# Pairs of maxima back to back, the last group projected by head, and the first pair of heads ahead of half the keys' products

## The chip, the core and the metric

The kernel runs on one core of a Trainium2 chip. Its engines work side by side, each through its own queue in order: TensorE multiplies matrices (a load of weights, then a matmul that streams columns past them into PSUM), VectorE and ScalarE work elementwise and read PSUM, GpSimd works elementwise in SBUF, and SyncE's queue issues DMAs. They wait for each other by semaphores that the kernel counts by hand. The metric is device time in microseconds (us) of one execution; lower is better.

## What is computed

One layer over 256 tokens of width 256 in three steps, each added to its input: cross-attention over a context of 4096 rows, a causal self-attention that subtracts a second softmax, and a mixture of experts.

```python
q = (layernorm(x) @ Wq.T)            # 16 heads of 64
k, v = ctx @ Wk.T, ctx @ Wv.T        # 4 groups of heads share one k, v of 64
x = x + concat(softmax(q @ k.T / 8) @ v) @ Wo.T
q, k1, k2, v = (layernorm(x) @ W.T for W in (awq, awk1, awk2, awv))   # 16 heads of 16
a = softmax(causal(q @ k1.T / 4)) - lam * softmax(causal(q @ k2.T / 4))
x = x + concat(a / sum(abs(a)) @ v) @ awo.T
x = x + routed_experts(layernorm(x)) + shared_mlp(layernorm(x))
```

## The kernel before

**Cross-attention** goes through four groups `g` of four heads. The 4 x 256 query columns of a group (`QCOLS`, 1024) are multiplied with 32 tiles of 128 keys; four tiles are a block `b`, eight blocks a group. In a block TensorE makes the scores of four tiles (`scores`, lines 1192 and 1193, a tile into `S[0]` or `S[1]` in turn), ScalarE takes their exponentials (`exps`, line 589, six buffers), and TensorE then adds the four weighted sums of values into `ACC[:, 0]` (`weighted`, line 1203). The sums of the exponentials are added by GpSimd (`pool_add`) and by VectorE (`vector_add`, into `ACC[:, 1]`).

The exponential needs each query's largest score ahead of time. So while group `g` is worked on, TensorE makes the products of group `g + 1` once more in 64 tiles, for their maxima alone, into the two banks of `MX`, and VectorE reduces them. A tile is made as a single (`fill_one`, line 1095, 128 rows: high and low parts of the keys) or two at once as a pair (`fill_pair`, line 1109, two matmuls of 64 rows on the two halves of the array; VectorE reduces both in one go, line 797). `PLANS` says for each block which places hold singles (first tuple) and pairs (second): places 1 to 8 stand behind each half tile of scores, 9 to 12 behind each weighted sum. Place 8 is between scores and weighted sums. A single waits until the tile two before it is reduced, a pair until all are.

At the end of a group TensorE multiplies the sums with ones (`sums`), so that each sum stands on every row, and the outputs are divided and projected (`project`). For groups 0 to 2 this lies beside the next group's work. For the last group it stands alone: VectorE inverts the sums in two halves (line 920) and multiplies each with its outputs (line 922), TensorE projects each half onto the others' in `MX` (line 1219), and VectorE adds `MX` to `xs` (`residual(1)`) and starts the norm. `idle` (line 1043) are matmuls without use that keep TensorE busy meanwhile.

**Hand-over.** SyncE asks for `w2` (4 MB) when the last weighted sum is done, for `sw1` when the last sums are there. ScalarE splits `w1` into a high and a low part in eight steps between the last exponential and the norm. Then TensorE makes queries, first keys and second keys in two halves of heads (`projected`, line 1274) and the values (line 1281). ScalarE takes their high parts out of PSUM (`q_part`, `k_part`), VectorE the rest (same names); three of each make the operands of the first eight heads, counted in `ak_ready`. ScalarE's queue holds copies of `w2` (`w2_high`) and of `sw1` between them.

**Self-attention** goes through eight pairs of heads `k`. Heads of the pairs 0 and 1 come from different halves of the products. For a pair TensorE makes the scores (`a_dots`, line 1305, which waits for three `ak_ready` more) and adds the mask (`a_masks`); VectorE takes the maxima (`maxima`, lines 962 and 964), ScalarE the exponentials with their sums (`a_exps`, line 676), VectorE the difference (`difference`), TensorE turns it and multiplies it with the values, which VectorE has copied (`v_part`, line 949).

Before the change the order of TensorE is: first halves of queries and both keys, second halves of queries and first keys, `a_dots(0)`, its masks, second half of second keys, values, `a_dots(1)`.

Of the kernel before, what the change touches and what calls it, by code (L numbers as in the profile page):

```python
# [61 lines left out]
PLANS = (((3, 4), (9, 11)), ((1, 2, 3, 4, 5, 6), (8,)), ((1, 2, 3, 4, 5, 6), (8, 10)), ((1, 2, 3, 4, 5, 6), (8,)),  # L62
         ((1, 2, 3, 4, 5, 6), (8, 10)), ((1, 2, 3, 4, 5, 6), (8,)), ((1, 2, 3, 4, 5, 6), (8, 10)), ((1, 2, 3, 4), ()))


def tiles_at(b):


    first = sum(len(one) + 2 * len(two) for one, two in PLANS[:b])
    one, two = PLANS[b]  # L70
    return [(p, first + n) for n, p in enumerate(one)], [(p, first + len(one) + 2 * n) for n, p in enumerate(two)]

# [28 lines left out]
def reduced(g):  # L101

    return FILLS * g


def build(nc, x, ctxT, wq, wk, wv, wo, awq, awk1, awk2, awv, awo, lam_in, signs_in, rw, rb, w1, b1, w2, b2, sw1, sb1, sw2, sb2, cw_dram, out):
    with ExitStack() as ctx:
# [144 lines left out]
        var_eps = sb("var_eps", [P, TT])  # L252
        minus_half = sb("minus_half", [P, TT])
# [54 lines left out]
        y_psum, res_sum = sem("y_psum"), sem("res_sum")  # L308

# [21 lines left out]
        def routed(p):  # L331


            bank = (S[1][:, 1], MX[:, 0], MX[:, 1])[p % FR]
            return bank[:, 0:TOK], bank[:, TOK:2 * TOK]

# [166 lines left out]
        def _(act):  # L503
# [136 lines left out]
            for k in range(W1_CHUNKS):  # L640
                split_high(w1_sb, w1h, k)
# [15 lines left out]
            q_part(0)  # L657
            act.wait_ge(w2_in, 16)
            for p in range(WR // 2):
                w2_high(p)  # L660
            k_part(0, 0)
            for p in range(WR // 2, WR):
                w2_high(p)
            k_part(0, 1)
            q_part(1)
            k_part(1, 0)
            act.wait_ge(sw_in[0], 16)
            for k in range(SW1_CHUNKS):
# [17 lines left out]
            for k in range(AH // 2 + 2):  # L686
# [7 lines left out]
                if k == 0:  # L694
                    k_part(1, 1)
                if k >= 2:
                    aT_copy(2 * k - 3)
                if k < AH // 2:
# [4 lines left out]
                    a_exps(2 * k + 1, 0)  # L703

# [25 lines left out]
        def _(dve):  # L730
# [61 lines left out]
            def reduce_pair(g, i):  # L792
# [3 lines left out]
                src = (MX, ACC)[i // 2 % 2] if g == 0 else MX  # L796
# [82 lines left out]
            for g in range(KV):  # L879
                for b in range(KT // 4):  # L880
# [14 lines left out]
                    for _, i in two[:1]:  # L895
                        reduce_pair(g + 1, i)
                    if g and g + 1 < KV and 2 <= b < 6:
# [7 lines left out]
                    for _, i in two[1:]:  # L905
                        reduce_pair(g + 1, i)
# [8 lines left out]
            for i in range(2):  # L915
                part = slice(i * TOK, i * TOK + TOK)
                if i == 0:
                    dve.wait_ge(sum_psum, KV)
                    dve.wait_ge(pv_done, TILES)
                nc.vector.reciprocal(rec[:, part], S[0][:, 0, part]).then_inc(sum_rec, 1)  # L920
                dve.wait_ge(sum_rec, 4 * (KV - 1) + i + 1)
# [548 lines left out]
```

## Time and profile before

| | |
|---|---|
| runs | 531.64, 532.22, 529.16 us; median 531.64 |
| the profiled execution | 527.63 us, span from first to last instruction 525.8 us |
| busy over the span | TensorE 501.5 us (95%), VectorE 356.0 (68%), GpSimd 322.3 (61%), ScalarE 289.5 (55%) |
| chain that ended last | TensorE 83%, VectorE 7%, ScalarE 3%, GpSimd 3% |
| stages, from the timeline | context products to 81 us, four groups to 381, hand-over to 401, self-attention to 454, experts to the end |

Times in the profile are counted from the first instruction. A busy share is an average over stages with different limits, so each stage has to be read by itself: which engine has no idle time there, and which wait ends last. The granted clock (PEclk) says at which of its two levels, 2.4 GHz (1.00) or 1.2 GHz (0.50), TensorE ran. A matmul's row is longer than its share of the engine, since matmuls are pipelined: what one costs is read from the starts of two that follow each other.

### The profile page before, as it was taken

To read this page: it belongs to the slowest core of one execution; us is meant where nothing else is said; L and a number is where in the kernel's file an instruction comes from. 1 tells how busy PE (TensorE), PEld (TensorE's weight loads), DVE (VectorE), ACT (ScalarE), POOL (GpSimd) and SP (SyncE) were. 2 spreads that over 40 slices of the span, in tenths; PEclk is the share of its full clock that TensorE was granted. 3 is DMA by queue.
4 is the path that set the end of the run, shared out by engine and by line. 5 is a ranking of instruction groups with operands and counts; after the bars stand their busy time and mean duration, and the time that the engine had idled before them with its cause. 6 is when DMAs were issued, how large, how long until landed. Compare 5 with 4: busy or idle time off the path is not lost.

```text
span 525.8 us, 7196 instructions
## 1 busy us (share of the span) xinstructions
PE 501.5 (95%) x2567; PEld 327.7 (62%) x2567; DVE 356.0 (68%) x582; ACT 289.5 (55%) x494; POOL 322.3 (61%) x213
## 2 busy tenths in 40 slices
PE   7999989999999999999999999999999686899997
PEld 5778765655654645555556555555468443699996
DVE  3488884986766887867978851542454998326785
ACT  2767744543557654557756546354647786143552
POOL 2523536777778998978999978675777230002551
PEclk8999999999999999999999999999999678999999
DMA  6222002000000000000000434000094000015200
GB/s 219 81 80 81 1 1 92 1 0 2 0 2 0 2 0 0 1 0 2 0 2 1 161 142 178 0 0 2 1 316 164 1 1 2 0 48 169 91 22 20
DMA packets 16251, 24.79 MB, mean 47 GB/s; under 512 B 1622, under 2 KB 12504, under 8 KB 15832
## 3 DMA queue, kind: packets, MB, share of 16 engines
q1 hardware_dynamic: 16216, 24.34, 13.5%
q8 instruction: 20, 0.33, 0.2%
q14 instruction: 15, 0.12, 0.1%
HBM read 24.01 MB, written 0.33 MB: 46 GB/s over the span
## 4 chain that ended last, share of the span: by engine, by line
PE 83%; DVE 7%; ACT 3%; POOL 3%; issue 2%; DMA 1%; SPq 0%; DVEq 0%; POOLq 0%; ACTq 0%
PE ACC L1203 22%; PE S L1192 12%; PE S L1193 11%; PE MX L1095 6%; PE ACC L1416 6%; PE S L1383 6%; PE MX L1109 4%; PE S L1132 3%; PE S L1144 3%; PE S L1065 2%; DVE mpart L797 1%; PE S L1274 1%; POOL w1l L475 1%; DMA wq_sb<-wq_dram 1%; PE MX L1336 1%
## 5 line engine op out<-in xcount | busy, mean ns | idle before, releaser
L438 POOL TENSOR_TENSOR sum_p<-sum_p,probs 128x512 f32<-128x512 f32 (+1 forms) x123 | 220.0, 1789 | 47.9 <-ACT probs L589 34.1
L589 ACT ACTIVATE probs<-S 128x1024 f32<-128x1024 f32 x128 | 129.7, 1026 | 124.2 <-PE S L1193 117.3
L1203 PE MATMUL ACC<-probs,V 128*64 128x512 f32 x512 | 120.2, 601 | 0.0
L803 DVE TENSOR_REDUCE mpart<-MX 128x1 f32<-128x512 f32 x126 | 86.8, 691 | 31.0 <-PE MX L1095 30.2
L1192 PE MATMUL S<-Q,K 128*128 128x512 f32 x256 | 106.6, 416 | 0.5 <-ACT probs L589 0.4
L1193 PE MATMUL S<-Q,K 65*128 65x512 f32 x256 | 101.2, 395 | 0.0
L797 DVE TENSOR_REDUCE mpart<-MX 128x2 f32<-128x1024 f32 x49 | 59.9, 1221 | 19.0 <-PE MX L1109 16.9
L1192 PEld LDWEIGHTS S<-Q,K 128*128 128x128 f32 x256 | 48.5, 189 | 38.6 <-issue 25.1
L1203 PEld LDWEIGHTS ACC<-probs,V 128*64 128x64 f32 x512 | 32.6, 136 | 58.6 <-issue 51.8
L849 DVE TENSOR_TENSOR ACC<-ACC,probs 128x512 f32<-128x512 f32 x65 | 45.0, 692 | 31.4 <-ACT probs L589 31.2
L480 POOL TENSOR_TENSOR w2hl<-w_sb,w2hl 128x256 fp32r<-128x256 f32 x32 | 23.5, 738 | 51.5 <-ACT w2hl L505 41.5
L1193 PEld LDWEIGHTS S<-Q,K 65*128 65x128 f32 x256 | 48.4, 189 | 9.1
L1095 PE MATMUL MX<-K,Q 128*128 128x512 f32 x126 | 50.1, 398 | 0.1
L420 POOL TENSOR_TENSOR cl<-raw,ch 128x1024 fp32r<-128x1024 f32 x8 | 19.1, 2394 | 38.6 <-ACT ch L505 38.6
L1095 PEld LDWEIGHTS MX<-K,Q 128*128 128x128 f32 x126 | 23.7, 188 | 7.6 <-DVE mpart L803 0.9
L1109 PE MATMUL MX<-K,Q 64*128 64x512 f32 x98 | 24.6, 496 | 0.5 <-ACT K L505 0.5
L1416 PE MATMUL ACC<-w2hl,hidh 128*128 128x256 f32 x128 | 24.4, 284 | 0.5 <-DVE hidl L1029 0.5
L505 ACT ACTIVATE K<-kraw 64x512 fp32r<-64x512 f32 x38 | 23.6, 625 | 0.7
L1109 PEld LDWEIGHTS MX<-K,Q 64*128 64x128 f32 x98 | 9.1, 183 | 21.7 <-DVE mpart L797 9.7
L1322 PE MATMUL MX<-ident,at 128*128 128x128 f32 x48 | 11.0, 351 | 11.0 <-DVE at L978 7.5
L1416 PEld LDWEIGHTS ACC<-w2hl,hidh 128*128 128x128 f32 x128 | 19.9, 192 | 0.7 <-issue 0.7
L797 DVE TENSOR_REDUCE mpart<-ACC 128x2 f32<-128x1024 f32 x16 | 19.4, 1213 | 0.0
(201 smaller groups left out, 872.1 us busy)
## 6 DMA issues: line engine op xcount, KB each, us to landing
w_sb<-w_dram SPq DMA_DIRECT2D x2, 4096.0 KB, 13.7
raw<-ctxT_dram SPq DMA_DIRECT2D x8, 512.0 KB, 3.7
spread<-cw_scratch SPq DMA_DIRECT2D x32, 128.0 KB, 3.0
sw_sb<-sw_dram SPq DMA_DIRECT2D x2, 1024.0 KB, 14.2
wq_sb<-wq_dram SPq DMA_DIRECT2D x1, 1024.0 KB, 6.7
wo_sb<-wo_dram SPq DMA_DIRECT2D x1, 1024.0 KB, 4.8
awk_sb<-awk_dram SPq DMA_DIRECT2D x2, 512.0 KB, 5.2
awq_sb<-awq_dram SPq DMA_DIRECT2D x1, 512.0 KB, 3.8
```

What stands on the lines that cost most here:

```text
L438: nc.gpsimd.tensor_tensor(total[:, cols], total[:, cols], probs[:, T % RING, cols], op=ALU.add).then_inc(psum_added, 1)
L589: nc.scalar.activation(probs[:, T % RING], S[T % 2].rearrange("p u q -> p (u q)"), ACT.Exp, scale=XSCALE).then_inc(probs_ready, 1)
L797: nc.vector.tensor_reduce(mpart[:, c, u:u + 2], src[:], AX.X, ALU.max).then_inc(mx_reduced, 2)
L803: nc.vector.tensor_reduce(mpart[:, c, u:u + 1], MX[:, i % 2, :], AX.X, ALU.max).then_inc(mx_reduced, 1)
L849: nc.vector.tensor_tensor(ACC[:, 1, :], ACC[:, 1, :], probs[:, T % RING, 0:CHUNK], op=ALU.add).then_inc(vsum, 1)
L1095: mm(MX[:, i % 2, :], Q1[g % 2][:, u * P:u * P + P], K1[g % 2][:, c * CHUNK:(c + 1) * CHUNK], start=True, stop=True).then_inc(mx_filled, 1)
L1109: last = mm(dst[:, w, :], Q1[g % 2][rows, q:q + P], K[g % 2][rows, c * CHUNK:(c + 1) * CHUNK], start=True, stop=True)
L1192: mm(S[T % 2][:, half, :], K1[g % 2][:, keys], Q1[g % 2][:, cols], start=True, stop=False)
L1193: last = mm(S[T % 2][:, half, :], K2[g % 2][0:HD + 1, keys], Q2[g % 2][0:HD + 1, cols], start=False, stop=True)
L1203: last = mm(ACC[HD * b:HD * b + HD, 0, :], V[:, t, g * HD:g * HD + HD], probs[:, T % RING, b * 512:b * 512 + 512], start=(t == 0), stop=(t ...
L1383: last = mm(dst, w, a, start=(k == 0), stop=(k == len(terms) - 1))
L1416: last = mm(ACC[:, t, 0:D], a[:, t * P:t * P + P], w, start=False, stop=(u == UNITS - 1 and k == len(terms) - 1))
```

## The change

`PLANS` has the same 64 tiles in a group, with two singles fewer and one pair more in the blocks 1, 3 and 5. In the blocks 1 to 6 two pairs stand at place 8, one behind the other: the first in `MX`, the second in `S[0]`, whose scores must have been taken by the exponential (`probs_ready`); the next block's scores wait until VectorE has reduced it (`mx_reduced`). VectorE reduces both at once, ahead of the addition of the block's last tile.

In the last group ScalarE copies the outputs out of PSUM undivided, in two halves, behind two of the eight steps on `w1`. TensorE makes the sums by columns (tokens on rows, four columns in each of two parts, `column_sums`) and projects each of the four heads for each half of the tokens by itself, eight products of 64 rows into eight banks (`LAST`). VectorE inverts two times four columns and multiplies and adds each product to `xs` in one operation; the sum of the groups 0 to 2 is added to `xs` before.

In the hand-over TensorE starts `a_dots(0)` ahead of the second halves of both keys. ScalarE takes the first keys out ahead of the wait for `w2`, prepares the second halves of the keys between the exponentials of the first pair, and splits `sw1` behind the exponentials of the pairs 0 and 1. VectorE's parts of these follow the maxima of the first pair, and the value copies stand ahead of the maxima of the second.

```diff
-PLANS = (((3, 4), (9, 11)), ((1, 2, 3, 4, 5, 6), (8,)), ((1, 2, 3, 4, 5, 6), (8, 10)), ((1, 2, 3, 4, 5, 6), (8,)),
-         ((1, 2, 3, 4, 5, 6), (8, 10)), ((1, 2, 3, 4, 5, 6), (8,)), ((1, 2, 3, 4, 5, 6), (8, 10)), ((1, 2, 3, 4), ()))
+PLANS = (((3, 4), (9, 11)), ((1, 2, 4, 5), (8, 8)), ((1, 2, 3, 4, 5, 6), (8, 8)), ((1, 2, 4, 5), (8, 8)),
+         ((1, 2, 3, 4, 5, 6), (8, 8)), ((1, 2, 4, 5), (8, 8)), ((1, 2, 3, 4, 5, 6), (8, 8)), ((1, 2, 3, 4), ()))
...
+def in_scores(b):
+    two = tiles_at(b)[1]
+    return two[1][1] if len(two) == 2 and two[0][0] == two[1][0] else None
...
+        LAST = [[(b, (w % 2 + b) % 2, bank) for b, bank in enumerate(banks)] for w, banks in enumerate(
+            ((S[0][:, 0], S[0][:, 1]), (S[1][:, 0], S[1][:, 1]), (MX[:, 0], MX[:, 1]), (ACC[:, 0], ACC[:, 1])))]
...
-            for k in range(W1_CHUNKS):
+            for k in range(2):
+                split_high(w1_sb, w1h, k)
+            act.wait_ge(pv_done, TILES)
+            for j in range(2):
+                copy(oT[:, KV - 1, j * TOK:j * TOK + TOK], ACC[:, 0, j * TOK:j * TOK + TOK]).then_inc(o_last, 1)
+            for k in range(2, W1_CHUNKS):
                 split_high(w1_sb, w1h, k)
...
             q_part(0)
+            k_part(0, 0)
             act.wait_ge(w2_in, 16)
             for p in range(WR // 2):
                 w2_high(p)
-            k_part(0, 0)
+            k_part(0, 1)
+            q_part(1)
             for p in range(WR // 2, WR):
                 w2_high(p)
-            k_part(0, 1)
-            q_part(1)
-            k_part(1, 0)
-            act.wait_ge(sw_in[0], 16)
-            for k in range(SW1_CHUNKS):
+            def shared_high(k):
                 split_high(sw1_sb.rearrange("p c n -> p (c n)"), sw1h, k)
...
-                    k_part(1, 1)
+                    k_part(1, 0)
...
+                if k == 0:
+                    k_part(1, 1)
+                    act.wait_ge(sw_in[0], 16)
+                if k < SW1_CHUNKS:
+                    shared_high(k)
...
-            def reduce_pair(g, i):
+            def reduce_pair(g, i, scores=False):
                 dve.wait_ge(mx_filled, reduced(g) + i + 2)
                 c, u = divmod(i, QT)
-                src = (MX, ACC)[i // 2 % 2] if g == 0 else MX
+                src = S[0] if scores else (MX, ACC)[i // 2 % 2] if g == 0 else MX
                 nc.vector.tensor_reduce(mpart[:, c, u:u + 2], src[:], AX.X, ALU.max).then_inc(mx_reduced, 2)
...
+                    if g + 1 < KV and in_scores(b) is not None:
+                        reduce_pair(g + 1, in_scores(b), True)
...
                     for _, i in two[1:]:
-                        reduce_pair(g + 1, i)
+                        if i != in_scores(b):
+                            reduce_pair(g + 1, i)
...
             fold(KV - 1)
             last_add()
-            for i in range(2):
-                part = slice(i * TOK, i * TOK + TOK)
-                if i == 0:
-                    dve.wait_ge(sum_psum, KV)
-                    dve.wait_ge(pv_done, TILES)
-                nc.vector.reciprocal(rec[:, part], S[0][:, 0, part]).then_inc(sum_rec, 1)
-                dve.wait_ge(sum_rec, 4 * (KV - 1) + i + 1)
-                nc.vector.tensor_tensor(oT[:, KV - 1, part], ACC[:, 0, part], rec[:, part], op=ALU.mult).then_inc(o_last, 1)
+            dve.wait_ge(y_early, 1)
+            for t in range(TT):
+                nc.vector.tensor_tensor(xs[:, t, :], MX[:, t, 0:D], xs[:, t, :], op=ALU.add).then_inc(y_sum, 1)
+            recq_v = recq.rearrange("p (b j t) -> p b j t", b=2, j=2)
+            k = 0
+            for w, pair in enumerate(LAST):
+                for b, t, bank in sorted(pair, key=lambda e: e[1]):
+                    if k in (0, 3):
+                        dve.wait_ge(sum_psum, KV + k // 3)
+                        nc.vector.reciprocal(recq_v[:, :, k // 3, :], (ACC[:, 1], ACC[:, 0])[k // 3][:, 0:4].rearrange("p (b t) -> p b t", b=2)).then_inc(q_rec, 1)
+                    if k % 2 == 0:
+                        if w + 1 < len(LAST):
+                            dve.wait_ge(y_pair, w + 1)
+                        else:
+                            dve.wait_ge(y_psum, 1)
+                    dve.wait_ge(q_rec, w // 2 + 1)
+                    dve.wait_ge(y_sum, k + 1)
+                    i = b * 4 + w // 2 * 2 + t
+                    nc.vector.scalar_tensor_tensor(xs[:, t, :], bank[:, 0:D], recq[:, i:i + 1], xs[:, t, :], ALU.mult, ALU.add).then_inc(y_sum if k < 6 else res_sum, 1)
+                    k += 1
             def residual(n):
                 dve.wait_ge(y_psum, n)
                 for t in range(TT):
-                    nc.vector.tensor_tensor(xs[:, t, :], (MX if n == 1 else S[0])[:, t, 0:D], xs[:, t, :], op=ALU.add).then_inc(res_sum, 1)
-            residual(1)
+                    nc.vector.tensor_tensor(xs[:, t, :], S[0][:, t, 0:D], xs[:, t, :], op=ALU.add).then_inc(res_sum, 1)
             layer_norm(1)
...
-            q_part(1)
-            k_part(1, 0)
...
                 if k == 0:
+                    q_part(1)
+                    k_part(1, 0)
                     k_part(1, 1)
+                    v_part()
                 if k:
                     difference(k - 1)
-                if k == 1:
-                    v_part()
...
-                pe.wait_ge(mx_reduced, reduced(g) + max(i + n - 2, 0))
+                if n:
+                    pe.wait_ge(mx_reduced, reduced(g) + max(i + n - 2, 0))
...
-            def fill_pair(g, i):
+            def fill_pair(g, i, scores=None):
                 c, u = divmod(i, QT)
                 if g == 0:
                     if i >= 4:
                         pe.wait_ge(mx_reduced, i - 2)
+                elif scores is not None:
+                    fill_waits(g, i, 0)
+                    pe.wait_ge(probs_ready, scores + 1)
                 else:
                     fill_waits(g, i, 2)
-                dst = (MX, ACC)[i // 2 % 2] if g == 0 else MX
+                dst = S[0] if scores is not None else (MX, ACC)[i // 2 % 2] if g == 0 else MX
...
+                    if g + 1 < KV and t % 4 == 0 and t and in_scores(t // 4 - 1) is not None:
+                        pe.wait_ge(mx_reduced, reduced(g + 1) + in_scores(t // 4 - 1) + 2)
...
-                            fill_pair(g + 1, i)
...
+                                last = project(b - 1, t)
+                            if b == 6:
+                                last.then_inc(y_early, 1)
...
-            sums(KV - 1)
-            for n in range(2 * KV - 2, 2 * KV):
-                idle(S[1][:, 0], (16, 7)[n - 2 * KV + 2])
-                pe.wait_ge(o_last, n - 2 * KV + 3)
-                for t in range(TT):
-                    last = project(n, t)
-            last.then_inc(y_psum, 1)
+            pe.wait_ge(psum_added, TILES - 1)
+            pe.wait_ge(vsum_folded, KV + 1)
+            def column_sums(j):
+                for n in range(4):
+                    i = n // 2 * 4 + j * 2 + n % 2
+                    last = mm((ACC[:, 1], ACC[:, 0])[j][:, n:n + 1], sum_p2[:, i * P:i * P + P], ones[:, 0:1], start=True, stop=True)
+                last.then_inc(sum_psum, 1)
+            column_sums(0)
+            pe.wait_ge(o_last, 1)
+            for w, pair in enumerate(LAST):
+                if w == 2:
+                    pe.wait_ge(o_last, 2)
+                    column_sums(1)
+                    pe.wait_ge(y_sum, TT)
+                if w == len(LAST) - 1:
+                    pe.wait_ge(q_rec, 2)
+                j = w // 2
+                for b, t, bank in pair:
+                    rows = slice(HD * b, HD * b + HD)
+                    last = mm(bank[:, 0:D], oT[rows, KV - 1, j * TOK + t * P:j * TOK + t * P + P], wo_sb[rows, 2 * KV - 2 + j, :], start=True, stop=True)
+                last.then_inc(y_psum if w == len(LAST) - 1 else y_pair, 1)
+            pe.wait_ge(y_sum, TT + 2)
...
-            idle(S[1][:, 0], 30)
+            idle(S[0][:, 0], 26)
...
-            for dst, w in ((S[0], awq_sb), (S[1], awk1_sb)):
-                projected(dst, w, 1)
+            projected(S[0], awq_sb, 1)
...
+                    projected(S[1], awk1_sb, 1)
                     projected(ACC, awk2_sb, 1)
                     projected_values()
```

## Rows read from the trace of the kernel before

**Rows 1.** Busy by stretch: PE, PEld, DVE, ACT, POOL; then clock, DMA, GB/s

```profile
81.00:314.00 233.00, 232.78 (x995) 127.32 (x993) 177.22 (x228) 131.00 (x150) 197.97 (x110) 1.00 0.06 20
...
411.40:425.00 13.60, 11.08 (x49) 6.72 (x49) 13.18 (x35) 10.45 (x47) 3.96 (x4) 0.50 0.00 0
```

**Rows 2.** Timeline of TensorE, an even block of group 1: start, us, engine, line

```profile
197.45 0.50 PE L1192 MATMUL S<-Q,K 128*128 128x512 f32 x1
...
202.47 0.39 PE L1193 MATMUL S<-Q,K 65*128 65x512 f32 x1
...
202.79 0.50 PE L1109 MATMUL MX<-K,Q 64*128 64x512 f32 x2
...
203.22 1.94 PE L1203 MATMUL ACC<-probs,V 128*64 128x512 f32 x8
...
205.08 0.50 PE L1109 MATMUL MX<-K,Q 64*128 64x512 f32 x2
...
207.38 0.50 PE L1192 MATMUL S<-Q,K 128*128 128x512 f32 x1
...
207.72 0.40 PE L1193 MATMUL S<-Q,K 65*128 65x512 f32 x1
...
207.95 0.40 PE L1095 MATMUL MX<-K,Q 128*128 128x512 f32 x1
...
216.72 0.50 PE L1192 MATMUL S<-Q,K 128*128 128x512 f32 x1
```

**Rows 3.** The costliest groups, exponentials: busy us, mean ns, idle before

```profile
L589 ACT ACTIVATE probs<-S 128x1024 f32<-128x1024 f32 x128 | 129.7, 1026 | 124.2 <-PE S L1193 117.3
```

**Rows 4.** Timeline of ScalarE and VectorE in the same block

```profile
201.73 2.19 ACT L589 ACTIVATE probs<-S 128x1024 f32<-128x1024 f32 x2 [0.38 <-PE S L1193]
...
203.39 1.23 DVE L797 TENSOR_REDUCE mpart<-MX 128x2 f32<-128x1024 f32 x1
```

**Rows 5.** Timeline of TensorE in the first stage, two pairs in a row

```profile
48.63 0.50 PE L1109 MATMUL MX<-K,Q 64*128 64x512 f32 x2
...
48.97 0.40 PE L1109 MATMUL ACC<-K,Q 64*128 64x512 f32 x2
```

**Rows 6.** Timeline of TensorE, second block of group 1

```profile
170.28 0.40 PE L1193 MATMUL S<-Q,K 65*128 65x512 f32 x1
...
170.70 0.50 PE L1095 MATMUL MX<-K,Q 128*128 128x512 f32 x1
```

**Rows 7.** Timeline of the hand-over: the norm's statistics, the idle matmuls

```profile
388.35 0.74 DVE L749 BATCH_NORM_STATS2 stats<-xs 128x6 f32<-128x256 f32 x2
...
387.47 3.44 PE L1043 MATMUL S<-maskb,identb 128*128 128x256 bf16 x30
```

**Rows 8.** Timeline of the first pairs of heads: ScalarE, VectorE, TensorE

```profile
396.55 1.03 ACT L505 ACTIVATE w2hl<-w_sb 128x256 fp32r<-128x256 f32 x3 [1.57 <-DMA w_sb<-w_dram]
...
398.19 0.75 DVE L942 SCALAR_TENSOR_TENSOR aks<-S,signs,aks 128x512 fp32r<-128x512 f32 x1 [2.48 <-ACT aks L654]
...
401.13 0.49 PE L1305 MATMUL S<-aks,aqh 32*128 32x512 f32 x1
...
402.57 1.89 PE L1274 MATMUL ACC<-xnT,awk_sb 128*128 128x256 f32 x8
...
404.62 0.69 ACT L654 ACTIVATE aks<-ACC,signs 128x512 fp32r<-128x512 f32 x1
...
407.11 0.41 ACT L676 ACTIVATE ex<-ACC,negmax 128x128 f32<-128x128 f32 x1
...
407.46 1.29 DVE L962 TENSOR_REDUCE negmax<-S 128x2 f32<-128x512 f32 x2 [1.38 <-PE S L1312]
...
412.23 0.74 DVE L949 COPY vs<-MX 128x256 f32<-128x256 f32 x2
```

**Rows 9.** Timeline of VectorE, maxima of two pairs of heads

```profile
412.90 1.28 DVE L962 TENSOR_REDUCE negmax<-S 128x2 f32<-128x512 f32 x2
...
417.65 1.28 DVE L962 TENSOR_REDUCE negmax<-S 128x2 f32<-128x512 f32 x2
```

## What the change is predicted to do

> **What bounds the kernel now.** I read the table of stretches first, because the page's 95% for TensorE is an average over stages. From 81 to 314 us, three of the four groups of cross-attention, TensorE is busy for 232.78 of 233.00 us, VectorE for 177 and ScalarE for 131, at the full granted clock [rows 1]: a matmul saved there is time saved. From 411 to 425 the clock is granted at 0.50 (the 1.2 GHz level), VectorE is busy for 13.18 of 13.60 us and TensorE for less [rows 1]: in self-attention VectorE sets the pace. I then read the timeline of TensorE in one block of four tiles, then what the other engines do in that block, and at last the hand-over from cross- to self-attention in order of time.
>
> **Part one, pairs of maxima.** A matmul of 512 columns takes a slot of 0.23 us (207.72 to 207.95) [rows 2]. A single covers 1 of the 64 tiles of maxima in a slot, a pair covers 2. The price of a pair depends on what stands beside it. An even block (2 pairs, 6 singles) runs from 197.45 to 207.38, 9.93 us; the odd block behind it (1 pair, 6 singles) to 216.72, 9.34 us [rows 2]. So a pair alone between weighted sums costs 0.59. It starts 0.32 behind the last score matmul instead of 0.23 and holds TensorE for 0.43 (202.79 to 203.22) [rows 2]; the rest is the change to and from matmuls of other shapes. What a second pair right behind the first costs, these blocks don't show, but the first stage does: there two pairs follow each other at 48.63 and 48.97, 0.34 apart [rows 5], and of the 16 such couples in that stage 12 stand 0.34 apart, one 0.31, and three that waited 0.88 or more. The bounds are 0.23 (a single's slot) and 0.59 (a pair alone); I take 0.34, the same instructions on operands of the same shape.
>
> Even blocks (9 of them, 3 in each of three groups) lose a pair alone and gain one behind another: 0.34 - 0.59 = -0.25 each, -2.2 in all. Odd blocks (9) lose two singles and gain a pair: 0.34 - 2 x 0.23 = -0.12 each.
>
> The second pair writes S[0], so it waits for the exponential of the tile two before the next block. In an even block that exponential starts at 201.73 [rows 4] and takes 1.03 [rows 3], so it ends at 202.76; the pair would start at 202.79 + 0.34 = 203.13, its weights some 0.2 earlier. Nothing waits. In an odd block a single is gone between the last matmul of that tile and of the next, so the pair comes 0.23 earlier against the exponential: four slots before the last score matmul (at t) plus 0.43 and 1.03 give t + 0.53, while the first pair starts at t + 0.32 and the second at t + 0.66 with weights wanted near t + 0.43. That wait is between 0 and 0.15 us; I take 0.08, so an odd block gains 0.04 to 0.05, and nine gain 0.4. Behind the waiting pair stand the weighted sums on TensorE's queue, and nobody else needs them sooner.
>
> Two odd blocks, the second of groups 1 and 2, hold a stall as well: a single at 170.70 comes 0.42 behind the matmul before it, not 0.23, and its row is 0.50 long instead of the 0.40 before it, so the next one is late by 0.1 again [rows 6], since VectorE is behind with its reductions. With four singles two matmuls further apart that stall of 0.3 goes: another -0.6 for both. TensorE's gain of part one is 2.2 + 0.4 + 0.6 = 3.2 us.
>
> The next block's first score must wait until the pair in S[0] is reduced. A reduction of a pair takes 1.23 and starts 0.60 behind the pair (203.39) [rows 2, 4]; two in a row end near 205.9 in the clock of that block. The next block would begin at 207.38 - 0.25 = 207.1. So 1.2 us are left, and the reciprocal and the addition that used to stand between the two come behind both. GpSimd, busy for 197.97 of 233.00 us [rows 1], gets 3 us less for the same work and is at 0.86 then.
>
> **Part two, the undivided last group.** Before, two reciprocals of 256 columns and two multiplications lie on VectorE's path between the sums and the norm, and the norm's statistics begin at 388.35 [rows 7]. After, ScalarE copies the two halves, TensorE makes four sums by columns twice and eight products of 64 rows, and VectorE does eight fused multiply-adds. Eight matmul instructions of one column have no row; the nearest are the idle matmuls at 387.47, 30 in 3.44 us [rows 7], 0.11 each, so 0.9 us for each set; with nothing for a column and all for the change of shape it would be 0.2, with the 0.22 of a projection's matmul 1.8. A product by head is two instructions, and eight instructions of that length take 1.89 with the tail of the last [rows 8], so 0.22 each; I get the first fused operation at 383.1, a hold near 385.0 for the second sums, and the last one near 386.8, so statistics from 387.1 on: 1.3 us earlier, between 0.3 and 2.0.
>
> **Part three, the first pair of heads.** It starts at 401.13 [rows 8], when TensorE is through with all of the first queries and keys but one product. After, its products need only three of the prepared operands. By TensorE alone it could start at 401.13 - 1.7 (eight matmuls of 0.22) - 1.3 = 398.1. But ScalarE's order puts three copies of w2 ahead of the third operand, and it waits for the w2 transfer until 396.55 [rows 8]. That transfer is asked for when the last weighted sum is done, so part two doesn't make it earlier. The copies, the operand's copy and VectorE's half then end where the second operand's do now, at 398.19 + 0.75 = 398.94 [rows 8]. So the pair starts at 399.0, 2.1 us earlier, and 0.9 of what TensorE gained is spent on this wait.
>
> What is late next is the second pair. It needs the two key products that now stand behind the first pair's masks and their preparation, which ScalarE does between exponentials. The masks' end is 1.44 behind the pair's start (401.13 to 402.57) [rows 8], so 400.4; eight matmuls more, and ScalarE begins the second key operand at 402.4. Today its row at 404.62 is followed by six exponentials up to 407.11, 2.5 us later, which takes 0.41 [rows 8], so the last operand starts 2.8 to 2.9 behind, at 405.2, takes 0.7, and VectorE's half takes 0.75: 406.7. The maxima of the second pair come 1.3 behind that, at 408.05, against 407.46 now [rows 8]: 0.6 later. From there on VectorE runs without a break: its turns are 4.75 us (412.90 to 417.65) [rows 9]. The value copies at 412.23, 0.74 long [rows 8], move into the idle time before those maxima. So the next turn starts at 412.90 + 0.6 - 0.7 = 412.8: 0.1 earlier. Parts two and three move work and win nearly nothing, between -2.1 (all of the earlier start) and +1.0 (the operands held up by a longer wait on ScalarE, whose copy of sw1, 1.0 long, now also stands between the pairs).
>
> **Sum.** -3.2 - 0.1 = -3.3 us. The profiled execution took 527.63 us (span 525.8); that is 4.0 under the median of the runs, 531.64, so the sum is made on it and taken off the median: 528.3 us, or 0.62% less. About 0.5%, 2.7 us, is what a measurement of this kernel can tell from no change. With the bounds of odd blocks (0 to 0.15) the forecast's own range is -2.4 to -4.2.
>
> **Rivals.** (a) The stage of self-attention keeps the earlier start: if the second pair isn't late, VectorE's turns begin up to 2.1 us earlier, -5.4 in all, 526.2. For it speaks that the first maxima do start earlier, against it the row of six exponentials between the operands. (b) A second pair costs a single's slot, 0.23: 18 x 0.11 more, -5.3 in all, 526.3. The 0.34 of the first stage speaks against it. The Trainium skill, TensorEngine Tiling (Array Packing), Theoretical Speedup, allows up to 2x for a contraction of at most 64 rows, which is this rival; the 0.34 measured here for two pairs in a row disagrees. (c) The change doesn't do what it says: the second pair pays for a change of shape like the first, 0.59. Then even blocks win nothing and odd ones lose 0.13, minus the 0.6 of the stall: +0.6, 532.2. Or the later stages give back 2 us, for instance by a granted clock that falls during the hand-over, where TensorE now has less to do: 530.3. (d) Slower: the second pairs wait for the exponentials. They stand on the shortest margin of the change, 0.1 to 0.2 us in each of 18 blocks. From 0.18 us of wait per pair the gain is gone; at 0.35, ScalarE being held by its key copies, the sum is +3.0, 534.6. Against it: ScalarE is idle before each of these exponentials.
>
> **How the numbers follow.** Forecast 0.52, (a) 0.16, (b) 0.05, (c) 0.17, (d) 0.10. Faster by over 0.5%: three quarters of the forecast's range, (a) and (b), together 0.60. Slower: (d), 0.10. The rest, 0.30, is within 0.5%. The range leaves out (d) and the half of (c) that loses, and takes in the spread of the runs before (529.16 to 532.22) around (a) and around (c): 525.2 to 531.6.
>
> **What would show it.** Starts of the two pairs 0.34 apart, even blocks of 9.68 us and odd ones of 9.2 to 9.35; and, in the times used here less the 3.2 us of part one, statistics of the norm at 387.1, the first pair of heads at 399.0 and the second pair's first maxima at 408.05; turns of 4.75 us after. Wrong would be a second pair that waits longer than 0.15, a first pair that starts before w2 has landed, or a clock of 1.2 GHz between 381 and 406.

## The result and the profile after

The changed kernel takes 522.95 us (median of 521.67, 523.05, 522.85, 523.40) beside 530.43 for the kernel before on the same chip (median of 531.64, 532.22, 529.16, 529.22): ratio 0.9885, 95% interval 0.9836 to 0.9934, in which the quotient of the two medians, 0.986, lies too. Timed again later in six runs it took 522.36 beside 527.64: 0.9897 (0.9873 to 0.9922). By these ratios it is faster by 1.0 to 1.2%, some 5.3 us as timed later, where 0.62% (3.3 us) was forecast, and the time lies 2.3 us below the range.

The profiled execution took 521.67 us (span 519.9). First the table of stretches (columns as in [rows 1]): the stretch that held three groups before (they now end at 306.83), then the stretch of self-attention at the lower clock.

```profile
81.00:314.00 233.00, 232.78 (x1018) 127.93 (x1018) 173.76 (x219) 133.13 (x154) 203.18 (x113) 1.00 0.09 33
402.60:419.70 17.10, 14.11 (x62) 8.49 (x64) 16.54 (x45) 15.55 (x68) 4.30 (x5) 0.50 0.00 0
```

TensorE is as full as before, and the same stretch holds 1018 matmuls where it held 995 [rows 1]: the groups became shorter by what their matmuls cost, not by idle time. Then TensorE's timeline in the blocks 4 to 6 of group 1, the counterpart of [rows 2].

```profile
192.95 0.50 PE L1236 MATMUL S<-Q,K 128*128 128x512 f32 x1
...
197.94 0.40 PE L1237 MATMUL S<-Q,K 65*128 65x512 f32 x1
198.27 0.49 PE L1151 MATMUL MX<-K,Q 64*128 64x512 f32 x2
198.60 0.39 PE L1151 MATMUL S<-K,Q 64*128 64x512 f32 x2
198.92 3.65 PE L1247 MATMUL ACC<-probs,V 128*64 128x512 f32 x16
202.51 0.50 PE L1236 MATMUL S<-Q,K 128*128 128x512 f32 x1
...
207.38 0.51 PE L1151 MATMUL MX<-K,Q 64*128 64x512 f32 x2
207.74 0.50 PE L1151 MATMUL S<-K,Q 64*128 64x512 f32 x2
208.17 1.08 PE L1247 MATMUL ACC<-probs,V 128*64 128x512 f32 x4
...
211.75 0.50 PE L1236 MATMUL S<-Q,K 128*128 128x512 f32 x1
```

An even block runs from 192.95 to 202.51, 9.56 us instead of 9.93. The pairs start 0.33 apart, as forecast, but the weighted sums follow the second one after 0.32, where they follow a pair that stands alone after 0.43 [rows 2]. From the last score matmul to the weighted sums it is 0.98 with the couple (197.94 to 198.92) and 0.75 with one pair (202.47 to 203.22 [rows 2]): the second pair adds 0.23, a single's slot. The odd block behind it takes 9.24, one of two in which the second pair waited a little (0.36 behind the first, its row 0.50 long, and 0.43 to the next); of the other seven, six take 9.12 to 9.14, and the second block of the first group takes 9.43 (9.64 before). The three groups, from first weighted sum to first weighted sum, fell from 77.02, 77.84 and 77.58 us to 75.29, 75.98 and 75.72: 5.45 us.

The hand-over, in order of time; the last weighted sum ends at 374.05 (381.21 before), and times "behind" below are counted from there. ScalarE, VectorE and TensorE:

```profile
379.34 0.74 DVE L772 BATCH_NORM_STATS2 stats<-xs 128x6 f32<-128x256 f32 x2
...
389.67 1.03 ACT L519 ACTIVATE w2hl<-w_sb 128x256 fp32r<-128x256 f32 x3 [1.93 <-DMA w_sb<-w_dram]
390.61 0.67 ACT L673 ACTIVATE aks<-ACC,signs 128x512 fp32r<-128x512 f32 x1
391.31 0.75 DVE L980 SCALAR_TENSOR_TENSOR aks<-ACC,signs,aks 128x512 fp32r<-128x512 f32 x1 [2.78 <-ACT aks L673]
392.11 0.38 PE L1369 MATMUL ACC<-aks,aqh 32*128 32x256 f32 x1 [1.65 <-DVE aks L980]
...
398.33 0.72 ACT L673 ACTIVATE aks<-ACC,signs 128x512 fp32r<-128x512 f32 x1
399.08 0.75 DVE L980 SCALAR_TENSOR_TENSOR aks<-ACC,signs,aks 128x512 fp32r<-128x512 f32 x1 [2.14 <-ACT aks L673]
399.89 0.38 PE L1369 MATMUL ACC<-aks,aqh 32*128 32x256 f32 x1 [1.00 <-DVE aks L980]
401.20 1.29 DVE L998 TENSOR_REDUCE negmax<-S 128x2 f32<-128x512 f32 x2 [0.70 <-PE S L1376]
405.97 1.28 DVE L998 TENSOR_REDUCE negmax<-S 128x2 f32<-128x512 f32 x2
```

The norm's statistics stand 5.29 behind (7.14 before), the first pair of heads 18.06 (19.92), but the third pair's maxima at 405.97 stand 31.92 behind (31.69 before): the 1.85 us are lost on the way. The rows say where: ScalarE waits 1.93 for w2, and TensorE then 1.65 and 1.00 for operands.

### The profile page after: what moved, and what is told of

Its sections match the earlier page's. It is cut to its first block, busy times and chain, and to the rows that moved or that the text cites. A ratio compares the mean times of both kernels' runs of the same rounds, so it can differ in the third digit from the quotient of the medians.

```text
span 519.9 us, 7216 instructions
## 1 busy us (share of the span) xinstructions
PE 494.7 (95%) x2560; PEld 324.3 (62%) x2560; DVE 351.6 (68%) x579; ACT 289.6 (56%) x496; POOL 322.7 (62%) x213
## 3 DMA queue, kind: packets, MB, share of 16 engines
q1 hardware_dynamic: 16216, 24.34, 13.6%
## 4 chain that ended last, share of the span: by engine, by line
PE 83%; DVE 6%; ACT 4%; DMA 4%; issue 1%; SPq 0%; POOL 0%; DVEq 0%; ACTq 0%
PE ACC L1247 22%; PE S L1236 13%; PE S L1237 11%; PE ACC L1481 6%; PE S L1448 6%; PE MX L1133 5%; PE S L1174 3%; PE S L1186 3%; PE MX L1151 3%; DMA w_sb<-w_dram 3%; PE MX L1400 2%; ACT ex L694 2%; DVE mpart L820 1%; PE S L1102 1%; DMA wq_sb<-wq_dram 1%
## 5 line engine op out<-in xcount | busy, mean ns | idle before, releaser
L1247 PE MATMUL ACC<-probs,V 128*64 128x512 f32 x512 | 118.2, 600 | 0.0
L826 DVE TENSOR_REDUCE mpart<-MX 128x1 f32<-128x512 f32 x108 | 74.4, 691 | 27.7 <-PE MX L1133 27.2
L820 DVE TENSOR_REDUCE mpart<-MX 128x2 f32<-128x1024 f32 x40 | 48.9, 1222 | 21.0 <-PE MX L1151 19.9
L1133 PE MATMUL MX<-K,Q 128*128 128x512 f32 x108 | 42.8, 396 | 0.0
L1133 PEld LDWEIGHTS MX<-K,Q 128*128 128x128 f32 x108 | 20.4, 189 | 5.6 <-DVE mpart L820 0.5
L820 DVE TENSOR_REDUCE mpart<-S 128x2 f32<-128x1024 f32 x18 | 21.9, 1214 | 0.0
L1151 PE MATMUL MX<-K,Q 64*128 64x512 f32 x80 | 20.0, 496 | 0.5 <-ACT K L519 0.5
```

The lines of the kernel that those rows point to most:

```text
L820: nc.vector.tensor_reduce(mpart[:, c, u:u + 2], src[:], AX.X, ALU.max).then_inc(mx_reduced, 2)
L826: nc.vector.tensor_reduce(mpart[:, c, u:u + 1], MX[:, i % 2, :], AX.X, ALU.max).then_inc(mx_reduced, 1)
L1133: mm(MX[:, i % 2, :], Q1[g % 2][:, u * P:u * P + P], K1[g % 2][:, c * CHUNK:(c + 1) * CHUNK], start=True, stop=True).then_inc(mx_filled, 1)
L1151: last = mm(dst[:, w, :], Q1[g % 2][rows, q:q + P], K[g % 2][rows, c * CHUNK:(c + 1) * CHUNK], start=True, stop=True)
L1247: last = mm(ACC[HD * b:HD * b + HD, 0, :], V[:, t, g * HD:g * HD + HD], probs[:, T % RING, b * 512:b * 512 + 512], start=(t == 0), stop=(t ...
```

## Experiments

Theory S: TensorE pays for the change of tile shape once per couple, so a second pair costs a single's slot. Rival R: the second pair costs 0.34 as forecast, and the rest came from the parts two and three.

**The pairs alone**: part one of the diff, nothing else.

```diff
-    ((1, 2, 3, 4, 5, 6), (8,)), ((1, 2, 3, 4, 5, 6), (8, 10)), ...
+    ((1, 2, 4, 5), (8, 8)), ((1, 2, 3, 4, 5, 6), (8, 8)), ...
```

> Part one alone: the two pairs back to back, projection and order of the heads as before. Theory S: the first matmul after a change of tile shape holds TensorE 0.10 us longer, and a couple of pairs pays that once, so the second pair costs 0.23 like a single; even blocks 9.57 and odd ones 9.13 us, the three groups 5.4 us shorter, and the whole 5.4 us (1.0%) below the kernel before. Theory R, as predicted: the second pair costs 0.34, the groups are 3.2 us shorter and the rest of the gain belongs to parts two and three; the whole 3.2 us (0.6%) below.

521.92 us, ratio 0.9907 (0.9877 to 0.9938); groups of 75.30, 76.05 and 75.79 us. All of the gain is here: S.

**Everything but the pairs**: the `PLANS` of before, with the parts two and three.

```diff
-    ((1, 2, 4, 5), (8, 8)), ((1, 2, 3, 4, 5, 6), (8, 8)), ...
+    ((1, 2, 3, 4, 5, 6), (8,)), ((1, 2, 3, 4, 5, 6), (8, 10)), ...
```

> Parts two and three without part one. Theory S with the prediction for these parts: the first pair of heads starts 18.0 us behind the last weighted sum (19.9 before) but the second pair's maxima 27.1 behind it (26.2 before), and the whole is within 0.6 us of the kernel before. Theory R with rival (a): these parts bring 2 us or more (0.4% and up).

527.96 us, ratio 1.0016 (0.9984 to 1.0049). Statistics of the norm at 5.29 behind, first pair of heads at 17.63, third maxima at 31.48 (31.69 before). These parts win 0.2 at that point and nothing that can be measured: rival (a) falls.

**An idle matmul between the two pairs** of the changed kernel (work without use, added).

```diff
                     pe.wait_ge(probs_ready, scores + 1)
+                    idle(S[0][:, 0], 1)
```

> The changed kernel with one idle matmul of the full height (256 columns, slot 0.11 us) between the two pairs, in 18 places. Theory S: the couple is split into two changes of shape more, 0.11 + 0.10 + 0.10 = 0.31 us a place, 5.6 us slower than the changed kernel, so about level with the kernel before. Theory R (a pair has its price, whatever stands beside it): 0.11 a place, 2.0 us slower than the changed kernel.

529.61 us, ratio 1.0046 (1.0024 to 1.0068) to the kernel before; the three groups are 7.5 us longer than with the change, even blocks 10.0. TensorE's timeline of a couple:

```profile
201.85 0.39 PE L1238 MATMUL S<-Q,K 65*128 65x512 f32 x1
202.17 0.51 PE L1152 MATMUL MX<-K,Q 64*128 64x512 f32 x2
202.60 0.28 PE L1080 MATMUL S<-maskb,identb 128*128 128x256 bf16 x1
202.82 0.50 PE L1152 MATMUL S<-K,Q 64*128 64x512 f32 x2
203.24 1.08 PE L1248 MATMUL ACC<-probs,V 128*64 128x512 f32 x4
```

From the last score matmul to the weighted sums it is 1.39 now. Against slots of 0.23 [rows 2] the three cases read alike: one pair, 0.75, is two slots and 0.29; a couple, 0.98, three slots and 0.29; the parted couple three slots, an idle matmul's 0.11 [rows 7] and twice 0.29, which is 1.38. So going to the other shape and back costs 0.29, for one pair or for two. S had counted 0.20 for it, hence 5.6 us in all where 7.5 came. The Trainium skill, TensorEngine Tiling (Array Packing), Key Properties, says that changing the tiling mode drains the engine; the trace agrees, with 0.29 us there and back.

**As many pairs, but apart**: the kernel before, its odd blocks with four singles and two pairs at the places 8 and 10.

```diff
-    ((1, 2, 3, 4, 5, 6), (8,)), ...
+    ((1, 2, 4, 5), (8, 10)), ...
```

> The kernel before with as many pairs as the change has (two in each of the blocks 1 to 6, two singles fewer in blocks 1, 3 and 5), but the second pair stands after the second weighted sum instead of behind the first pair. Theory S (the change of tile shape costs, and standing together pays it once): each odd block trades two singles, 0.47, for a pair that stands alone, 0.59; odd blocks 9.46 us instead of 9.34, even blocks 9.93 as before, the stall in the second blocks of two groups gone (-0.6); in all +0.5 us, ratio 1.001. Rival N (the gain comes from the number of pairs, since VectorE reduces two tiles in one go and TensorE makes two in a slot): odd blocks 9.1 to 9.2, groups 2 to 5 us shorter, ratio 0.991 to 0.996.

528.68 us, ratio 1.0007 (0.9982 to 1.0033). TensorE's timeline, two starts of blocks:

```profile
207.75 0.50 PE L1192 MATMUL S<-Q,K 128*128 128x512 f32 x1
...
217.25 0.50 PE L1192 MATMUL S<-Q,K 128*128 128x512 f32 x1
```

An odd block takes 9.50 (9.34 before), and the three groups are 0.9 us longer than before. A pair that stands alone costs more than the two singles it replaces: more pairs by themselves gain nothing, the gain comes with their standing together.

**Part two alone.**

```diff
-            sums(KV - 1)
+            column_sums(0)
+            pe.wait_ge(o_last, 1)
+            for w, pair in enumerate(LAST):
...
```

> Part two alone. Times behind the end of the last weighted sum. Theory W (ScalarE's wait for w2 sets the hand-over): statistics of the norm at 5.3 instead of 7.1, but the operands of the first pair of heads stand behind all six copies of w2, which begin when w2 lands near 15.3, so the pair starts at 19.3 instead of 19.9 and the third maxima at 31.0 to 31.1 instead of 31.7. Rival P (TensorE's products set it): the whole 1.85 comes through, first pair at 18.05, third maxima at 29.8.

527.03 us, ratio 0.9986 (0.9955 to 1.0017). Statistics at 5.29 behind, first pair of heads at 19.37, third maxima at 31.12, 0.6 earlier than before. ScalarE's, VectorE's and TensorE's rows of it:

```profile
394.28 1.03 ACT L511 ACTIVATE w2hl<-w_sb 128x256 fp32r<-128x256 f32 x3 [3.51 <-DMA w_sb<-w_dram]
...
397.41 0.75 DVE L965 SCALAR_TENSOR_TENSOR aks<-ACC,signs,aks 128x512 fp32r<-128x512 f32 x1 [0.74 <-ACT aks L665]
...
398.22 0.38 PE L1349 MATMUL ACC<-aks,aqh 32*128 32x256 f32 x1 [1.23 <-DVE aks L965]
```

ScalarE waits 3.51 us for w2 instead of 1.57 [rows 8], and the operands come behind that. This is theory W.

**Part three alone.**

```diff
-            for dst, w in ((S[0], awq_sb), (S[1], awk1_sb)):
-                projected(dst, w, 1)
+            projected(S[0], awq_sb, 1)
...
                 if k == 0:
+                    projected(S[1], awk1_sb, 1)
                     projected(ACC, awk2_sb, 1)
```

> Part three alone, statistics of the norm at 7.1 behind the last weighted sum as before. Theory W: first pair of heads near 18.2 (19.9 before), the second pair 7.8 behind it as in the changed kernel, where it was 5.0, since its second key operand stands behind six exponentials of the first pair: 26.0 instead of 24.9, third maxima at 32.1 instead of 31.7, so this part by itself loses 0.4. Rival: the second pair is not later than before, 24.9 or less, and the third maxima come at 31.0 or less.

528.21 us, ratio 1.0002 (0.9973 to 1.0030). First pair at 18.20, second pair 7.78 behind it at 25.98 (5.0 behind it before), third maxima at 32.06, 0.4 later than before. The first pair's lead is spent on the second, and the two parts nearly cancel; W again. In the whole time neither part differs from the kernel before by more than its interval; what tells them apart are these places in the trace.

**The copies of w2 later**: the changed kernel, ScalarE prepares the first operands ahead of its wait for w2.

```diff
-            act.wait_ge(w2_in, 16)
-            for p in range(WR // 2):
-                w2_high(p)
             k_part(0, 1)
             q_part(1)
-            for p in range(WR // 2, WR):
+            act.wait_ge(w2_in, 16)
+            for p in range(WR):
                 w2_high(p)
```

> The changed kernel with ScalarE's copies of w2 moved behind the operands of the first pair of heads, so that these don't wait for the transfer. If the wait for w2 holds that pair, as predicted, it starts 1.3 us earlier (16.7 us behind the last weighted sum instead of 18.0), the second pair's maxima come 1.3 earlier too (25.8 instead of 27.1), and the whole is 1.3 us below the changed kernel. If VectorE's chain of turns is bound elsewhere, the whole stays level.

520.51 us, ratio 0.9876 (0.9844 to 0.9909). The first pair of heads starts at 16.35 behind, the third maxima at 30.21 (31.92 with the change, 31.73 when it was profiled again): the wait for w2 was what held the hand-over. The whole is 1.9 us below the changed kernel as timed later, though the two ratios' intervals overlap.

**The second key operand earlier**, on top of that: ScalarE takes it after two of the six exponentials.

```diff
                     a_exps(2 * k, 1)
+                    if k == 0:
+                        k_part(1, 1)
                     act.wait_ge(amax_ready, 3 * k + 3)
...
-                    k_part(1, 1)
```

> The changed kernel with the w2 copies behind the first operands on ScalarE (as in the run before that did this), and the second half of the second keys taken out by ScalarE after two of the six exponentials that stood ahead of it. Theory W: the first pair of heads at 16.35 behind the last weighted sum, the second pair no longer 7.75 but 6.75 behind it, when TensorE is through with the values; second maxima at 25.05, third at 29.2 (30.2 without this move), about 1 us less, near 519.5 us. Rival: TensorE or VectorE holds the second pair anyway, it stays within 0.2 us of 24.1 and the time does not change.

519.75 us, ratio 0.9827 (0.9791 to 0.9862). The second pair of heads stands at 23.06 and its maxima begin at 24.37, 1.07 earlier than without this move (the 25.05 expected was counted from the second of these reductions, which stands at 24.97). But the third maxima came at 29.98, 0.23 earlier instead of 1.0. VectorE's timeline, and under it GpSimd's:

```profile
402.33 1.21 DVE L1007 SCALAR_TENSOR_TENSOR ratio<-rec,neglam,esum 128x2 f32<-128x2 f32 x2
```

```profile
400.89 2.50 POOL L489 TENSOR_TENSOR sw1l<-sw_sb,sw1h 128x512 fp32r<-128x512 f32 x2 [5.21 <-PE ACC L1376]
```

Two ratios took 1.21 us, where they take 0.35 or 0.36 elsewhere (405.83 in the run before this one: 0.35). Read singly, the first took 1.08 instead of 0.22, and was done within 0.02 us of GpSimd's subtraction at 403.39.

**sw1 one pair of heads later**, on top of that, so that this subtraction moves away.

```diff
-                if k == 0:
+                if k == 1:
                     act.wait_ge(sw_in[0], 16)
-                if k < SW1_CHUNKS:
-                    shared_high(k)
+                if 1 <= k < SW1_CHUNKS + 1:
+                    shared_high(k - 1)
```

> As the run with the second key operand earlier, but ScalarE splits each chunk of sw1 one pair of heads later, so that GpSimd's two subtractions that follow the first chunk no longer lie beside VectorE's ratios of the first pair. Theory K (the row of 1.08 us for a ratio that takes 0.22 elsewhere is a collision with GpSimd's subtraction, and it alone took back 0.86 of the 1.07 won): the ratio at 0.22 again, second maxima at 24.4 behind the last weighted sum as before this edit, third maxima at 29.1 instead of 29.98, the time 0.9 us less, near 518.9 us. Rival: the ratio waits for something else that is due at 27.4 behind the last weighted sum; its row stays near 1.1, the third maxima near 30.0.

VectorE's timeline, then GpSimd's:

```profile
400.45 0.36 DVE L1007 SCALAR_TENSOR_TENSOR ratio<-rec,neglam,esum 128x2 f32<-128x2 f32 x2
...
405.21 1.35 DVE L1007 SCALAR_TENSOR_TENSOR ratio<-rec,neglam,esum 128x2 f32<-128x2 f32 x2
```

```profile
403.90 2.51 POOL L489 TENSOR_TENSOR sw1l<-sw_sb,sw1h 128x512 fp32r<-128x512 f32 x2 [10.12 <-ACT sw1h L519]
```

The ratio of the first pair is short again and the third maxima stand at 29.13, as expected: theory K. But the subtraction now lies beside the ratio of the next pair, which takes 1.35 and ends 0.15 behind GpSimd (406.41), one short ratio later, and the fourth maxima are at 34.89, later than the 34.74 of the run before. 520.57 us, ratio 0.9865 (0.9838 to 0.9892), not the 518.9 expected: the collision was moved, not removed. The Trainium skill, SBUF — State Buffer, "SBUF: two separate sides", says that a VectorE operation with two SBUF inputs and a GpSimd operation that reads SBUF take the port pair they share as an exclusive lock; the two long rows agree: in each, the ratio that was held ends as GpSimd's operation does.

**The first block's pairs together too**, on top of that.

```diff
-PLANS = (((3, 4), (9, 11)), ...
+PLANS = (((3, 4), (9, 9)), ...
```

> The previous edit, and the two pairs of the first block of a group put back to back behind its first weighted sum too, as the change does in the blocks 1 to 6. Theory S (a pair right behind another costs 0.33 to 0.23 instead of 0.59): first blocks of 10.25 us in the first group (10.61 before) and 10.80 in the second and third (11.15), 1.1 us less in all, near 517.8 us. Rival V (VectorE, which reduces both before the low part of the queries and the low part of the keys, comes later to the singles of the second block): second blocks of 9.7 to 9.9 instead of 9.57, and nothing or 0.3 us is left of the gain.

519.01 us, ratio 0.9836 (0.9809 to 0.9863). From the first block's first weighted sum to the second's it is 9.94 in the first group (10.61 before this edit), but 11.24 and 11.25 in the other two (11.16). GpSimd's additions in group 1, VectorE's row of the low part of the keys beside them, and the single on TensorE that waits behind it:

```profile
157.72 7.90 POOL L452 TENSOR_TENSOR sum_p<-sum_p,probs 128x1024 f32<-128x1024 f32 x3
...
163.31 2.86 DVE L899 TENSOR_TENSOR K<-kraw,K 64x512 fp32r<-64x512 f32 x1
...
166.82 0.50 PE L1132 MATMUL MX<-K,Q 128*128 128x512 f32 x1 [0.16 <-DVE mpart L825]
```

Counted from first score to first score, the first blocks are 0.34 to 0.36 shorter in all three groups: the price is that of S. But the second blocks of the groups 1 and 2 are 0.43 longer (9.56 and 9.57, from 9.13 and 9.14), and that is V, though earlier than expected, in the second block's scores: VectorE comes late to the singles there. It does so because the low part of the keys, 0.68 us long at 153.51, takes 2.86 and 2.76 in these two places (1.72 and 1.61 before this edit). It starts earlier by 1.6 and 1.4 us, but in all four cases it ends 0.55 behind GpSimd's third addition (165.62 in the rows above). This looks like the two ratios again, yet no run moved these additions, so that they hold it is not shown. Of the 1.1 us 0.4 is left.

The two runs with the same orders behind the last weighted sum show one thing more. Stretches of self-attention, first the run before this one, then this one (granted clock behind the five engines):

```profile
401.50:418.60 17.10, 14.69 (x66) 9.01 (x67) 16.61 (x41) 15.17 (x62) 6.42 (x6) 0.50 0.00 0
```

```profile
402.90:416.50 13.60, 11.21 (x49) 6.87 (x51) 13.18 (x33) 11.87 (x49) 6.42 (x6) 0.50 0.00 1
```

One execution had the 1.2 GHz level for 17.1 us, the other for 13.6, with the same instructions. That is worth some 0.6 us at the end (144.13 and 143.51 behind).

**The changed kernel again**, with no edit.

> The changed kernel itself beside these runs, to have its time from the same session: 522 to 523 us, ratio 0.988 to 0.993, as with the pairs alone.

522.36 us, ratio 0.9897 (0.9873 to 0.9922), the same as the pairs alone. The three versions with the second key operand earlier, at 519.0 to 520.6 us, beat it and the kernel before; which of the three is best the intervals of their ratios don't tell.

## Why the prediction was wrong

**The second pair, the step that failed.** The forecast took 0.34 for it, "the same instructions on operands of the same shape": the distance between the starts of two pairs. But 0.11 of that distance belongs to the way there and back, which is in the price of the pair alone already. What the second adds is read to the start of what stands behind it: 0.98 - 0.75 = 0.23. The trace of before held that row too. TensorE's timeline in the first stage, directly behind the couple of [rows 5]:

```profile
49.30 0.50 PE L1132 MATMUL S<-ch,wkh 128*128 128x512 f32 x1
```

It comes 0.33 behind the second pair, not the 0.43 of a pair alone. Eighteen second pairs at 0.11 less make 2.0 us, the gap between 3.3 and 5.3. This is rival (b), which had 0.05, and its sum of 5.3 is what the runs beside each other show (527.64 to 522.36). The sentence of the Trainium skill named with it, TensorEngine Tiling (Array Packing), Theoretical Speedup, was set aside with the 0.34; measured, two tiles for one slot of 0.23 is its 2x for the second of a couple, while a pair alone at 0.59 against two singles at 0.47 shows none of it.

**The level.** The price alone doesn't put the time below the range: 5.3 us off the 531.64 that the forecast started from is 526.3, still inside 525.2 to 531.6. The other part is that start, a median of three runs. The kernel before had later medians of 527.26 (23 runs), 527.20 (29) and 527.64 (11), about the 527.63 of its profiled execution. The prediction saw these 4.0 us and took the higher figure. Of the 5.35 us between 528.3 and 522.95, 2.0 are the second pair's price and some 3.3 this level; why the first runs were long is not known. The sum's own range was also misadded: odd blocks with a wait of 0 to 0.15 give -2.7 to -4.0, not -2.4 to -4.2; neither holds 5.3.

**The rest of part one.** Even blocks gained 0.35 each, not 0.25; odd ones, without the stall, 0.20 (seven) and 0.10 (two), not 0.04 to 0.05: 1.0 and 1.2 us more, the 2.2 between the 3.2 forecast for this part and 5.45. The price is 2.0 of it. The wait of odd blocks, put at 0.08 each, shows in two only; against that, the other seven gained 0.20 where two singles (0.47) less 0.23 would be 0.24, and why is not shown. The stall of 0.3 in the second blocks of the groups 1 and 2 went, as forecast: those blocks shrank by 0.49 and 0.50 us. The first group's second block held one like it, which the forecast did not see (a single at 91.44, 0.42 behind the matmul before it); there it stayed (89.72, again 0.42 behind), and the block shrank by 0.21. Rival (d) did not happen beyond these two waits. In the block shown VectorE had reduced S[0] at 201.24, 1.3 ahead of the next block's first score, as forecast (1.2).

**Part two** made the statistics 1.85 us earlier, not 1.3, inside 0.3 to 2.0; the 0.11 for a matmul of one column held (eight in 1.05).

**Part three** was right in its mechanism. The first pair of heads waited for w2 and started at 18.06 behind (17.8 forecast), TensorE idle for 1.65 before it (0.9 forecast; part two gave 0.55 more, and the pair came 0.27 later). The second pair's maxima stand at 27.15 behind (26.84 forecast), the turns behind them are 4.76 (4.75). The third maxima are 0.2 later than before in this execution and 0.2 earlier without the pairs, around the 0.1 that was forecast; w2's copies began 15.62 behind in the one and 15.19 in the other.

**What the profiles add by chance.** The two profiled executions differ by 5.96 us. Of these 1.72 lie ahead of the first exponential (82.11 and 80.40), where nothing was changed: the changed kernel, profiled again, had it at 82.08. From 8.60 to 12.10 us the kernel before was granted 0.51 and made 9 matmuls, the changed one 1.00 and 17; but the changed kernel's second profile has 11 matmuls there with 1.00 granted. So this delay is not the change; that it is the clock is not shown. And 1.0 us was lost behind the third maxima, with 17.1 us at the lower clock instead of 13.6; the run with the pairs alone lost 1.1 there with the code of before and 17.1 us too, so this loss goes with the clock, not with the change. What decides between 13.6 and 17.1 us stays open.

## What to carry to other kernels

Where TensorE changes between tile shapes, put the instructions of one shape next to each other: the way to another shape and back cost 0.29 us here, and a 64-row pair that by itself costs more than two full matmuls costs one when it follows another. Read a price to the start of the instruction behind it, not between two of a kind. Work that is brought forward wins only if each queue it passes lets it: here a copy that needs a transfer stood ahead of an operand, then exponentials, then GpSimd beside VectorE, and each of these took back 0.9 to 1.7 us.

## Not expected of the hardware

A VectorE operation on two numbers in each partition took 1.08 us (0.22 otherwise) beside a GpSimd subtraction in SBUF, and ended 0.02 behind it. The change of tile shape cost the same 0.29 us for one pair as for two. The granted clock fell to 1.2 GHz for 13.6 or 17.1 us in the same stage of the same instructions, so that two executions differ there by more than the parts two and three did together.
